# Local attention layers on one core: Gelu in three pieces, and a new order of work on four engines

## The chip, the cores and the metric

The kernel runs on one core of a Trainium2 chip. The metric is the device time of one execution in microseconds; three runs of the kernel before took 2652.13, 2652.89 and 2654.3 us.

## What is computed

Three residual blocks on x of shape (8, 256, 128), each followed by a layer norm: a state-space block, a cross-attention block, and six layers of local attention with a feed-forward part. The change is in the last. One layer, cut to what matters:

```python
def local_attention(q, k, v):            # windows of 32, each sees itself and the one before
    sim = jnp.where(mask, -big, jnp.einsum('bhwie,bhwje->bhwij', bq, bk2) * QK_SCALE)
    return jnp.einsum('bhwij,bhwje->bhwie', jax.nn.softmax(sim, -1), bv2)
def attn_layer(x, Wqkv, qs, ksc, Wo):    # 16 heads of 64
    q, k, v = split(x @ Wqkv)
    q, k = l2norm(q) * qs, l2norm(k) * ksc
    q = q * cos * scale + rotate_half(q) * sin * scale        # k with 1 / scale
    return local_attention(q, k, v) @ Wo
def ffn_layer(x, g, bln, W1, b1, W2, b2):   # 341 wide
    a, gate = jnp.split((layernorm(x) * g + bln) @ W1 + b1, 2, -1)
    return a * gelu(gate, exact) @ W2 + b2
for i in range(6):
    x = attn_layer(shift_tokens(x), ...) + x
    x = ffn_layer(shift_tokens(x), ...) + x
```

shift_tokens moves the second half of the channels down by one token.

## The kernel before

The local layers are in window_layers. A unit is one tile of 128 tokens; two tiles (t = 0 and 1) make one of the 8 sequences, and 6 layers x 8 sequences make 48 items. The work is a software pipeline over slots. Each of the five engine programs calls slot(i, t, stages) with the same list, and within a slot the order of the instructions on each engine is written out by hand. Stages: A projects unit u = 2i + t; B does scores and softmax of the unit before (v); C finishes the attention of the unit two before (wu) and starts its layer norm; D does the gate half of the feed-forward part of item i - 2, E its other half. The loop over i from 2 to 47 runs slot(i, 0, "ABCD") and slot(i, 1, "ABCE"), so that 46 passes of two slots make most of the time; four slots stand ahead of it and four after it. Engines meet through semaphores alone.

In a slot, on the engines (lines of the kernel before):
- **PE**: six projections of 512 columns (L1731), transposes of the qk result in four groups (L1725), scores in two halves of 8 heads (L1668 to L1678), transposes of the probabilities in four groups (L1694), times V (L1715), the output projection (16 matmuls, L1797), the shifted tokens' transpose (L1633), the two W1 halves (L1735; three column chunks each for gate and value) and W2 (L1825). Two banks (psA) take turns for projections and qk transposes: fill n may start when the one two before it is evacuated. Scores have one buffer (psS), so the second half waits until VectorE has subtracted the maximum of the first.
- **ScalarE**: squares of the projections (L1433), copies out of PSUM (L1398 to L1440), the exponentials (L1425), Ln and Exp for the norms (L1482 to L1495), layer-norm scaling (L1448), Gelu of three chunks (L1474). Gelu needs another activation table: a load (charged to L1474) ahead of the three, and one back (L1475).
- **VectorE**: the projections times the rotary tables (L1557), sums of squares (L1566), maximum and subtraction (L1525, L1530), denominators and reciprocal (L1534, L1536), x1 = attention + residual (L1577), the layer norm's statistics of the shifted x1 (L1592, L1595), its normalised rows (L1607), the gated product (L1546), x2 (L1602).
- **GpSimd**: rotation sums (L1358, L1359), the tables (L1349), normalising the probabilities in two halves (L1341), adding a bias (L1380), scaling q and k by their norms (L1366).
- **SyncE** issues the DMAs in its own order. When x1 is written it copies it, shifted, into xsC with two DMAs for t = 0 (128 rows of 64 columns, then 127 rows) and a third of one row for t = 1 (L1291 to L1294); the statistics on VectorE wait for these.

The second half of VectorE's slot reads:

```python
if "B" in stages:
    denominators(v, 0)
    less_maximum(v, 1)
if "A" in stages: ...            # row norms rn
if "E" in stages:
    gated(0)
    gated(1)
if "C" in stages:
    dve.wait_ge(xsC_ready[t], i * (32, 48)[t])
    dve.bn_stats(out=statC[:, :], in_=xsC[:, t, :]).then_inc(dve_chain, 1)
```

## Time and profile before

| | before |
|---|---|
| median of three runs | 2652.89 us |
| profiled execution | 2654.81 us |
| its span | 2653.0 us |
| PE busy | 2395.7 us (90%) |
| VectorE busy | 1932.1 us (73%) |
| ScalarE busy | 1747.1 us (66%) |
| GpSimd busy | 1551.9 us (58%) |
| granted TensorE clock, mean | 0.979 |

The span runs from the first to the last recorded instruction. Busy times are sums over instructions and say nothing on who waits for whom; the order of starts in the timelines does. PE is the name of TensorE's matmuls, DVE of VectorE, ACT of ScalarE, POOL of GpSimd. In a timeline a row with x4 holds four instructions in a row, and [1.19 <-ACT f_kT L1440] says that the engine stood idle 1.19 us before it until that instruction ended.

### The profile page before, as it was taken

To read this page: it belongs to the slowest core of one execution; us is meant where nothing else is said; L and a number is where in the kernel's file an instruction comes from. 1 tells how busy PE (TensorE), PEld (TensorE's weight loads), DVE (VectorE), ACT (ScalarE), POOL (GpSimd) and SP (SyncE) were. 2 spreads that over 40 slices of the span, in tenths; PEclk is the share of its full clock that TensorE was granted. 3 is DMA by queue.
4 is the path that set the end of the run, shared out by engine and by line. 5 is a ranking of instruction groups with operands and counts; after the bars stand their busy time and mean duration, and the time that the engine had idled before them with its cause. 6 is when DMAs were issued, how large, how long until landed. Compare 5 with 4: busy or idle time off the path is not lost.

```text
span 2653.0 us, 62535 instructions
## 1 busy us (share of the span) xinstructions
PE 2395.7 (90%) x22929; PEld 1571.2 (59%) x22929; DVE 1932.1 (73%) x2967; ACT 1747.1 (66%) x3296; POOL 1551.9 (58%) x1359
## 2 busy tenths in 40 slices
PE   6898699996999999999999999999999999999995
PEld 3555366663566666666666666666666666666664
DVE  4899777776777777777777777777777777777773
ACT  5888454443666767767667676676776766767762
POOL 4787523233666666566666666666666666666660
PEclk8999899998999999999999999999999999999996
DMA  2322200000221221222212212222122121221220
...
DMA packets 102906, 140.33 MB, mean 53 GB/s; under 512 B 63040, under 2 KB 63936, under 8 KB 102336
## 3 DMA queue, kind: packets, MB, share of 16 engines
q1 hardware_dynamic: 102848, 139.57, 19.7%
q8 instruction: 34, 0.56, 0.1%
...
## 4 chain that ended last, share of the span: by engine, by line
issue 30%; POOL 26%; PE 11%; DVE 5%; ACT 1%; POOLq 1%; DMA 0%; DVEq 0%; SPq 0%; ACTq 0%
POOL f_qkr L1359 8%; POOL f_qkr L1366 5%; POOL f_Pr L1341 5%; POOL f_qkr L1358 5%; DVE f_m L1557 4%; PE f_psA L1731 4%; PE f_psD L1825 3%; POOL f_tab L1349 2%; PE f_psO L1715 2%; PE f_psP L1694 2%; ACT f_sq L1433 1%; POOL xall L1380 1%; POOLq L1349 1%; POOLq L1380 0%; PE f_psD L1735 0%
## 5 line engine op out<-in xcount | busy, mean ns | idle before, releaser
L1341 POOL TENSOR_TENSOR f_Pr<-f_Pr,f_rden 128x384 f32<-128x384 f32 x384 | 310.4, 829 | 677.2 <-DVE f_rden L1536 677.2
L1557 DVE TENSOR_TENSOR f_m<-f_psA,f_tab 128x1024 f32<-128x1024 f32 x384 | 452.5, 1220 | 245.4 <-ACT f_sq L1433 245.4
L1731 PE MATMUL f_psA<-f_W,f_xT 128*128 (+1 forms) x1152 | 605.1, 618 | 16.4 <-issue 9.6
L1366 POOL TENSOR_TENSOR f_qkr<-f_qkr,f_rn 128x1024 f32<-128x1024 f32 x192 | 360.9, 1899 | 0.3 <-DVE f_rn L1586 0.3
L1433 ACT ACTIVATE f_sq<-f_psA 128x512 f32<-128x512 f32 x384 | 228.8, 596 | 144.7 <-PE f_psA L1731 138.9
L1694 PEld LDWEIGHTS f_psP<-ident,f_Pr 128*96 128x96 f32 x1536 | 166.3, 127 | 265.4 <-POOL f_Pr L1341 198.2
L1408 ACT ACTIVATE f_PT<-f_psP 96x512 f32<-96x512 f32 x384 | 226.7, 590 | 129.0 <-PE f_psP L1694 123.1
L1694 PE MATMUL f_psP<-ident,f_Pr 128*96 128x128 f32 x1536 | 237.7, 278 | 53.2 <-POOL f_Pr L1341 50.8
L1358 POOL TENSOR_TENSOR f_qkr<-f_m 128x512 f32<-128x512 f32 x192 | 244.1, 1271 | 56.8 <-DVE f_m L1557 56.8
L1715 PE MATMUL f_psO<-f_PT,f_V 96*64 96x64 f32 x6144 | 265.3, 229 | 3.3
L1731 PEld LDWEIGHTS f_psA<-f_W,f_xT 128*128 128x128 f32 x1152 | 183.3, 195 | 140.8 <-issue 63.1
L1715 PEld LDWEIGHTS f_psO<-f_PT,f_V 96*64 96x64 f32 x6144 | 212.3, 138 | 67.4 <-issue 51.8
L1725 PE MATMUL f_psA<-ident,f_qkr 128*128 128x128 f32 x1536 | 245.8, 283 | 2.7 <-DVE f_m L1557 1.5
L1359 POOL TENSOR_TENSOR f_qkr<-f_m 128x512 f32<-128x512 f32 x192 | 243.8, 1270 | 0.0
L1525 DVE TENSOR_REDUCE f_mx<-f_psS 128x8 f32<-128x768 f32 x192 | 178.9, 932 | 80.8 <-PE f_psS L1678 80.8
L1534 DVE TENSOR_REDUCE f_den<-f_Pr 128x8 f32<-128x768 f32 x192 | 181.2, 944 | 71.4 <-ACT f_Pr L1425 71.2
L1566 DVE TENSOR_REDUCE f_ssq<-f_sq 128x32 f32<-128x2048 f32 x96 | 218.5, 2276 | 0.0
L790 POOL TENSOR_TENSOR x_Es<-x_E 128x512 f32<-128x512 f32 x64 | 81.0, 1266 | 205.7 <-DVE x_E L893 205.7
L1725 PEld LDWEIGHTS f_psA<-ident,f_qkr 128*128 128x128 f32 x1536 | 169.1, 141 | 41.0 <-issue 2.5
L1530 DVE TENSOR_TENSOR f_Pr<-f_psS,f_mx 128x768 f32<-128x768 f32 x192 | 183.8, 958 | 10.7
L283 POOL TENSOR_TENSOR m_Hs<-m_Hs,m_Cb 128x1024 f32<-128x1024 f32 x64 | 151.2, 2369 | 63.6 <-DVE m_Hs L471 63.6
L1425 ACT ACTIVATE f_Pr<-f_Pr 128x768 f32<-128x768 f32 x192 | 160.8, 838 | 41.4 <-DVE f_Pr L1530 41.4
...
## 6 DMA issues: line engine op xcount, KB each, us to landing
...
```

Of the source, the lines that this page charges most:

```text
L1341: pool.tensor_tensor(pv, pv, rv.unsqueeze(3).broadcast_to([P, 2, 2, KEYS]), ALU.mult).then_inc(Pr_ready[g][j], 1)
L1358: pool.tensor_tensor(qv[:, :, 0, :], mv[:, 0, :, 0, :], mv[:, 1, :, 1, :], ALU.add)
L1359: pool.tensor_tensor(qv[:, :, 1, :], mv[:, 0, :, 1, :], mv[:, 1, :, 0, :], ALU.add).then_inc(rot_done[j], 1)
L1366: pool.tensor_tensor(qv, qv, rn[:, j * H:(j + 1) * H].unsqueeze(2).broadcast_to([P, H, DH]), ALU.mult).then_inc(qkr_ready[j], 1)
L1408: act.activation(PT[:, j, :, :], psP[0:KEYS, :, :], ACT.Copy).then_inc(P_free[g][j], 1)
L1433: act.activation(sq[:, n * 512:(n + 1) * 512], psA[n % 2][:, :], ACT.Square).then_inc(squared[n], 1)
L1557: dve.tensor_tensor(m12[:, j, :, half].rearrange("p m (h d) -> p m h d", d=DH), psA[n % 2][:, :].rearrange("p (h d) -> p h d", d=DH).unsqu ...
L1566: dve.tensor_reduce(ssq[:, :], sq[:, :].rearrange("p (h d) -> p h d", d=DH), axis=AX.X, op=ALU.add).then_inc(ssq_ready, 1)
L1694: ins = pe.transpose(psP[0:KEYS, n, :], Pr[:, g, (h % 2) * 4 + h // 2, :], ident[:, :])
L1715: ins = pe.matmul(psO[(h % 2) * DH:(h % 2) * DH + DH, h // 2, half * HQ:(half + 1) * HQ], V96[:, tile, half, hh_ * DH:(hh_ + 1) * DH], PT[ ...
L1725: ins = pe.transpose(p[:, c * P:(c + 1) * P], qkr[:, q, col:col + P], ident[:, :])
L1731: pe.matmul(psA[n % 2][:, :], xT[:, t, :], weights(i, W_QKV + n * 512, 512), start=True, stop=True).then_inc(A_full[n_fill], 1)
```

## The change

It changes the order in which four engines issue the same work in a slot; SyncE's program is left as it is.
- **ScalarE**: Gelu's table is loaded by an explicit instruction after the second square; its three chunks run apart, after the fourth square, after the first qk copy and after the output copy, and the load back follows the third. The copy of the previous keys goes to the front of the slot. The first exponential moves between the third and fourth qk copies. The second exponential moves behind the second copy of probabilities, and both behind the layer norm's Ln and Exp.
- **VectorE**: maximum and subtraction become two functions, called one after the other. The second pair moves behind the layer norm's statistics, gated products 0 and 1 ahead of these, the row norms rn behind the subtraction, the second denominators to the end of the slot.
- **GpSimd**: the k half is rotated first; the halves of the normalisation stand between the other operations; the q rotation and the tables come after the first two halves.
- **PE**: the W1 groups of the gate and value halves move ahead of the second transposes of the probabilities; the qk transposes and times V alternate in another way; the first scores come before the third qk transposes; the fifth projection moves ahead of the second scores.

The diff, cut:

```diff
         def _(pool):
             pool.wait_ge(setup, 1)
-            def normalise_probs(v, g):
+            def normalise_probs(v, g, j):
                 pool.wait_ge(rden_ready[g], v + 1)
-                for j in range(2):
-
-                    pv = Pr[:, g, :, :].rearrange("p (a c) k -> p a c k", a=2)[:, :, 2 * j:2 * j + 2, :]
-                    rv = rden[:, g, :].rearrange("p (a c) -> p a c", a=2)[:, :, 2 * j:2 * j + 2]
-                    pool.tensor_tensor(pv, pv, rv.unsqueeze(3).broadcast_to([P, 2, 2, KEYS]), ALU.mult).then_inc(Pr_ready[g][j], 1)
+                pv = Pr[:, g, :, :].rearrange("p (a c) k -> p a c k", a=2)[:, :, 2 * j:2 * j + 2, :]
+                rv = rden[:, g, :].rearrange("p (a c) -> p a c", a=2)[:, :, 2 * j:2 * j + 2]
+                pool.tensor_tensor(pv, pv, rv.unsqueeze(3).broadcast_to([P, 2, 2, KEYS]), ALU.mult).then_inc(Pr_ready[g][j], 1)
             def scaled_tables(u, i, t):
...
             def slot(i, t, stages):
                 u, v, wu = i * 2 + t, i * 2 + (t - 1), i * 2 + (t - 2)
                 if "A" in stages:
-                    rotate(u, t, 0)
                     rotate(u, t, 1)
-                    scaled_tables(u + 1, i + t, 1 - t)
-                if "B" in stages:
-                    normalise_probs(v, 0)
+                if "B" in stages:
+                    normalise_probs(v, 0, 0)
                 if "C" in stages:
                     weights_here(pool, i - 1, share_of(W_O))
                     pool.wait_ge(x1_ready, wu + 1)
                     alone(pool, passed)
                     pool.tensor_tensor(tile_of(i - 1, t), x1[:, t, :], weights(i - 1, W_B2, D), ALU.add).then_inc(x1b_ready, 1)
                 if "B" in stages:
-                    normalise_probs(v, 1)
+                    normalise_probs(v, 0, 1)
+                if "A" in stages:
+                    rotate(u, t, 0)
+                    scaled_tables(u + 1, i + t, 1 - t)
+                if "B" in stages:
+                    normalise_probs(v, 1, 0)
                 if "A" in stages:
                     scale(u, t, 0)
+                if "B" in stages:
+                    normalise_probs(v, 1, 1)
+                if "A" in stages:
                     scale(u, t, 1)
             scaled_tables(0, 0, 0)
...
                     dst = kT[:, q, c0:c0 + 4, WIN:WIN + P] if n % 2 else qT[:, q, c0:c0 + 4, :]
                     act.activation(dst, src, ACT.Copy).then_inc(A_free[4 + n], 1)
+                def gate_gelu(c):
+                    if c != 1:
+                        at_least(act, (h01_ready, None, h2_ready)[c], (i - 2) * (2, 0, 1)[c])
+                    src, j = bank_of(c)
+                    if c != 1:
+                        act.wait_ge(gate_full[j], i - 1)
+                    act.activation(ge[0:FC[c], c, :], src[0:FC[c], :], ACT.Gelu, bias=bias_col(3 + c)[0:FC[c], :]).then_inc(ge_ready, 1)
+
+                if "B" in stages and q == 1:
+                    act.activation(kT[:, 1, :, 0:WIN], kT[:, 0, :, P:P + WIN], ACT.Copy).then_inc(kprev_ready, 1)
                 if "A" in stages:
                     square(0)
                 if "D" in stages:
...
                     act.activation(xnT[:, :], psD[0][:, 0:T2], ACT.Identity, bias=weights(i - 2, W_LN + 1, 1), scale=weights(i - 2, W_LN, 1)).then_inc(xnT_ready, 1)
                 if "A" in stages:
                     square(1)
+                if "D" in stages:
+                    act.preload_act_table_set(GELU)
+                if "A" in stages:
+                    square(2)
                 if "C" in stages:
                     evacuate_probs(1, 0)
                 if "A" in stages:
-                    square(2)
-                if "B" in stages and q == 1:
-                    act.activation(kT[:, 1, :, 0:WIN], kT[:, 0, :, P:P + WIN], ACT.Copy).then_inc(kprev_ready, 1)
-                if "A" in stages:
                     square(3)
+                if "D" in stages:
+                    gate_gelu(0)
                 if "C" in stages:
                     evacuate_probs(1, 1)
                 if "B" in stages:
                     evacuate_qk(0)
+                if "D" in stages:
+                    gate_gelu(1)
+                if "B" in stages:
+                    evacuate_qk(1)
                 if "C" in stages:
                     evacuate_out(1)
-                if "B" in stages:
-                    evacuate_qk(1)
                 if "D" in stages:
-                    at_least(act, h01_ready, (i - 2) * 2)
-                    at_least(act, h2_ready, i - 2)
-                    for c in range(3):
-                        src, j = bank_of(c)
-                        if c != 1:
-                            act.wait_ge(gate_full[j], i - 1)
-                        act.activation(ge[0:FC[c], c, :], src[0:FC[c], :], ACT.Gelu, bias=bias_col(3 + c)[0:FC[c], :]).then_inc(ge_ready, 1)
+                    gate_gelu(2)
                     act.preload_act_table_set(LN_EXP)
                 if "B" in stages:
                     evacuate_qk(2)
+                    exponentials(0)
                     evacuate_qk(3)
-                    exponentials(0)
                 if "A" in stages:
                     act.wait_ge(ssq_ready, u + 1)
                     act.activation(lnq[:, :], ssq[:, :], ACT.Ln, bias=consts[:, 0:1], scale=SSQ_SCALE).then_inc(lnq_done, 1)
                     act.wait_ge(lnq_done, u + 1)
                     act.activation(rn0[:, :], lnq[:, :], ACT.Exp, bias=consts[:, 1:2], scale=-0.5).then_inc(rn0_ready, 1)
+                    evacuate_v(0)
+                if "B" in stages:
+                    evacuate_probs(0, 0)
+                if "A" in stages:
                     evacuate_tokens(u + 1, 1 - t)
-                    evacuate_v(0)
-                if "B" in stages:
-                    evacuate_probs(0, 0)
-                    exponentials(1)
-                    evacuate_probs(0, 1)
                 if "C" in stages:
                     act.wait_ge(momC_ready, wu + 1)
                     act.activation(lnC[:, :], momC[:, 1:2], ACT.Ln, bias=eps_col).then_inc(act_chain, 1)
                     act.wait_ge(act_chain, wu + 2)
                     act.activation(rstdC[:, :], lnC[:, :], ACT.Exp, scale=-0.5).then_inc(rstdC_ready, 1)
+                if "B" in stages:
+                    evacuate_probs(0, 1)
+                    exponentials(1)
                 if "A" in stages:
                     evacuate_v(1)
                 if "B" in stages:
...
             dve.tensor_copy(maskb[:, :, :], mask32[:, 1, :].unsqueeze(1).broadcast_to([P, GH // 2, KEYS])).then_inc(setup, 1)
             dve.sem_inc(x2_done, 16)
-            def less_maximum(v, g):
+            def maximum(v, g):
                 dve.wait_ge(S_full[g], v + 1)
                 dve.tensor_reduce(mx[:, g, :].rearrange("p (a c) -> p a c", a=2), S4, axis=AX.X, op=ALU.max).then_inc(mx_done[g], 1)
+
+            def less_maximum(v, g):
                 dve.wait_ge(mx_done[g], v + 1)
                 at_least(dve, P_free[g][1], v)
...
                 if "A" in stages:
                     dve.wait_ge(tab_ready, u + 1)
-                    for n in range(4):
-                        table_products(n)
+                    table_products(0)
+                    table_products(1)
+                    table_products(2)
+                    table_products(3)
                     dve.wait_ge(squared[3], u + 1)
                     dve.tensor_reduce(ssq[:, :], sq[:, :].rearrange("p (h d) -> p h d", d=DH), axis=AX.X, op=ALU.add).then_inc(ssq_ready, 1)
+                if "B" in stages:
+                    maximum(v, 0)
+                    less_maximum(v, 0)
                 if "E" in stages:
                     dve.wait_ge(ge_ready, (i - 1) * 3)
                     gated(2)
-                if "B" in stages:
-                    less_maximum(v, 0)
                 if "C" in stages:
                     dve.wait_ge(wo_full, wu + 1)
...
                     dve.tensor_tensor(x1[:, t, :], psO[:, 0, :], tile_of(i - 1, t), ALU.add).then_inc(x1_ready, 1)
                 if "B" in stages:
                     denominators(v, 0)
-                    less_maximum(v, 1)
-                if "A" in stages:
-                    dve.wait_ge(rn0_ready, u + 1)
-
-                    at_least(dve, qkr_ready[1], u)
-                    dve.tensor_scalar(rn[:, 0:H], rn0[:, 0:H], 1e12, 8.0, ALU.min, ALU.mult)
-                    dve.tensor_scalar(rn[:, H:2 * H], rn0[:, H:2 * H], 1e12, None, ALU.min).then_inc(rn_ready, 1)
                 if "E" in stages:
+                    dve.wait_ge(ge_ready, (i - 1) * 3)
                     gated(0)
                     gated(1)
                 if "C" in stages:
...
                     alone(dve, passed)
                     dve.bn_aggr(out=momC[:, :], in_=statC[:, :]).then_inc(momC_ready, 1)
                 if "B" in stages:
-                    denominators(v, 1)
+                    maximum(v, 1)
+                    less_maximum(v, 1)
+                if "A" in stages:
+                    dve.wait_ge(rn0_ready, u + 1)
+
+                    at_least(dve, qkr_ready[1], u)
+                    dve.tensor_scalar(rn[:, 0:H], rn0[:, 0:H], 1e12, 8.0, ALU.min, ALU.mult)
+                    dve.tensor_scalar(rn[:, H:2 * H], rn0[:, H:2 * H], 1e12, None, ALU.min).then_inc(rn_ready, 1)
                 if "E" in stages:
                     dve.wait_ge(w2_full, i - 1)
                     dve.wait_ge(x1b_ready, (i - 1) * 2)
...
                     at_least(dve, xn_full, i - 1)
                     dve.tensor_scalar(hatC[:, t, :], xsC[:, t, :], momC[:, 0:1], rstdC[:, :], ALU.subtract, ALU.mult).then_inc(hatC_ready, 1)
+                if "B" in stages:
+                    denominators(v, 1)
             slots(dve, slot)
...
                     ins.then_inc(xn_full, 1)
                 if "A" in stages:
                     project(1)
-                if "D" in stages:
-                    pe.wait_ge(w1_loaded, (i - 1) * 16)
-
-                    pe.wait_ge(xnT_ready, i - 1)
-                    w1(1, 2, gate_full)
                 if "E" in stages:
-
                     pe.wait_ge(ge_ready, (i - 2) * 3 + 2)
                     w1(0, 0, a_full)
                     w1(0, 1, a_full)
+                if "D" in stages:
+                    pe.wait_ge(w1_loaded, (i - 1) * 16)
+
+                    pe.wait_ge(xnT_ready, i - 1)
+                    w1(1, 2, gate_full)
                 if "C" in stages:
                     transpose_probs(1, 0)
                 if "A" in stages:
                     project(2)
                     project(3)
-                if "C" in stages:
-                    transpose_probs(1, 1)
-                    times_v(1, 0)
-                if "B" in stages:
-                    pe.wait_ge(qkr_ready[0], v + 1)
-                    transpose_qk(0)
-                if "C" in stages:
-                    times_v(1, 1)
-                if "B" in stages:
-                    pe.wait_ge(qkr_ready[1], v + 1)
-                    transpose_qk(1)
                 if "E" in stages:
                     pe.wait_ge(ge_ready, (i - 1) * 3)
                     w1(0, 2, a_full)
                 if "D" in stages:
-
+                    pe.wait_ge(w1_loaded, (i - 1) * 16)
+
+                    pe.wait_ge(xnT_ready, i - 1)
                     at_least(pe, h01_ready, (i - 2) * 2)
                     w1(1, 0, gate_full)
                     w1(1, 1, gate_full)
-                if "B" in stages:
+                if "C" in stages:
+                    transpose_probs(1, 1)
+                if "B" in stages:
+                    pe.wait_ge(qkr_ready[0], v + 1)
+                    transpose_qk(0)
+                if "C" in stages:
+                    times_v(1, 0)
+                if "B" in stages:
+                    pe.wait_ge(qkr_ready[1], v + 1)
+                    transpose_qk(1)
+                if "C" in stages:
+                    times_v(1, 1)
+                if "B" in stages:
+                    scores(0)
                     transpose_qk(2)
-                    scores(0)
-                    transpose_qk(3)
                 if "C" in stages:
                     weights_here(pe, i - 1, share_of(W_2))
...
                         ins = pe.matmul(psO[:, 0, :], oT[:, t, c, :], weights(i - 1, W_O + c * D, D), start=(c == 0), stop=(c == CH - 1))
                     ins.then_inc(wo_full, 1)
                 if "B" in stages:
+                    transpose_qk(3)
+                if "A" in stages:
+                    project(4)
+                if "B" in stages:
                     scores(1)
                 if "A" in stages:
...
                     if "E" in stages:
                         pe.wait_ge(h2_ready, i - 1)
                     transpose_tokens(u + 1, i + t, 1 - t)
-                    project(4)
                 if "B" in stages:
                     transpose_probs(0, 0)
                 if "A" in stages:
```

## Rows read from the trace of the kernel before

**Rows 1.** One line, 700 to 1100 us: the layer-norm scaling, once per pass.
```profile
L1448 ACT ACTIVATE f_xnT<-f_psD,f_W x10: 563/564/565, 704.0 to 1072.4; 128x256 f32<-128x256 f32 x10
```

**Rows 2.** Groups of lines, 650 to 2600 us: Gelu's table load.
```profile
L1474 ACT ACT_TABLE_LOAD x47 | 60.3, 1283 | 15.9 <-PE f_psD L1735 15.9
```

**Rows 3.** Timeline of PE, one pass: start, duration, line, operation, [idle before].
```profile
1524.03 2.05 PE L1731 MATMUL f_psA<-f_W,f_xT 128*128 x4
...
1525.92 0.60 PE L1694 MATMUL f_psP<-ident,f_Pr 128*96 128x128 f32 x4
...
1527.72 0.69 PE L1715 MATMUL f_psO<-f_PT,f_V 96*64 96x64 f32 x16
...
1528.34 0.66 PE L1725 MATMUL f_psA<-ident,f_qkr 128*128 128x128 f32 x4
...
1528.83 1.03 PE L1735 MATMUL f_psD<-f_xnT,f_W 128*128 128x256 f32 x4
...
1529.69 0.60 PE L1725 MATMUL f_psA<-ident,f_qkr 128*128 128x128 f32 x4
...
1530.23 0.34 PE L1668 MATMUL f_psS<-f_maskb,f_same_row 64*128 64x384 bf16 x2
...
1534.95 0.34 PE L1668 MATMUL f_psS<-f_maskb,f_same_row 64*128 64x384 bf16 x2 [1.19 <-ACT f_kT L1440]
...
1544.32 2.26 PE L1731 MATMUL f_psA<-f_W,f_xT 128*128 x4
```

**Rows 4.** Timeline of ACT, the same pass.
```profile
1521.74 0.60 ACT L1433 ACTIVATE f_sq<-f_psA 128x512 f32<-128x512 f32 x1 [0.73 <-PE f_psA L1731]
...
1525.58 0.41 ACT L1456 ACTIVATE f_kT<-f_kT 128x256 f32<-128x256 f32 x1
...
1529.03 0.60 ACT L1440 ACTIVATE f_kT<-f_psA 128x512 f32<-128x512 f32 x1
...
1534.26 0.59 ACT L1440 ACTIVATE f_kT<-f_psA 128x512 f32<-128x512 f32 x1
...
1540.74 0.58 ACT L1417 ACTIVATE f_Vt<-f_psA 128x512 f32<-128x512 f32 x1
...
1541.22 0.59 ACT L1421 ACTIVATE f_oT<-f_psO 128x512 f32<-128x512 f32 x1
...
1542.31 0.60 ACT L1433 ACTIVATE f_sq<-f_psA 128x512 f32<-128x512 f32 x1 [0.50 <-PE f_psA L1731]
...
1553.46 0.84 ACT L1425 ACTIVATE f_Pr<-f_Pr 128x768 f32<-128x768 f32 x1 [0.84 <-DVE f_Pr L1530]
```

**Rows 5.** Timeline of DVE, the same pass.
```profile
1534.16 0.29 DVE L1577 TENSOR_TENSOR f_x<-f_psO,xall 128x128 f32<-128x128 f32 x1 [0.67 <-PE f_psO L1797]
...
1536.72 0.91 DVE L1525 TENSOR_REDUCE f_mx<-f_psS 128x8 f32<-128x768 f32 x1
...
1537.66 0.96 DVE L1530 TENSOR_TENSOR f_Pr<-f_psS,f_mx 128x768 f32<-128x768 f32 x1
...
1558.55 0.29 DVE L1592 BATCH_NORM_STATS2 f_statC<-f_xsC 128x6 f32<-128x128 f32 x1
...
1559.10 0.92 DVE L1534 TENSOR_REDUCE f_den<-f_Pr 128x8 f32<-128x768 f32 x1
```

**Rows 6.** Timeline of DVE, 674 to 706 us, before the loop.
```profile
677.50 0.29 DVE L1577 TENSOR_TENSOR f_x<-f_psO,xall 128x128 f32<-128x128 f32 x1 [0.50 <-PE f_psO L1797]
...
681.78 0.29 DVE L1592 BATCH_NORM_STATS2 f_statC<-f_xsC 128x6 f32<-128x128 f32 x1 [0.51 <-DMA f_xsC<-f_x]
...
696.14 0.29 DVE L1577 TENSOR_TENSOR f_x<-f_psO,xall 128x128 f32<-128x128 f32 x1 [0.49 <-PE f_psO L1797]
...
700.57 0.29 DVE L1592 BATCH_NORM_STATS2 f_statC<-f_xsC 128x6 f32<-128x128 f32 x1 [0.64 <-DMA f_xsC<-f_x]
```

**Rows 7.** Timeline of POOL, the pass of rows 3.
```profile
1519.43 1.62 POOL L1341 TENSOR_TENSOR f_Pr<-f_Pr,f_rden 128x384 f32<-128x384 f32 x2 [2.75 <-DVE f_rden L1536]
...
1521.00 3.76 POOL L1366 TENSOR_TENSOR f_qkr<-f_qkr,f_rn 128x1024 f32<-128x1024 f32 x2
```

23 lines of the change are left out of this document (12 added, 11 removed).

## The prediction

> **What bounds the kernel now.** I read the page's busy shares first (in the table above: PE 90%, everything else 58 to 73%), then the list of waits, then the timelines of the four engines over one pass of the loop, since the change only reorders work and its price must be read as distances between starts. The layer-norm scaling runs once per pass, so its ten starts give the period: (1072.4 - 704.0) / 9 = 40.93 us [rows 1]; 46 passes are 1883 us of the span, and the change touches little else. In a pass PE stands still in a few places. The largest is the second block of scores: it waits 1.19 us for a copy that ScalarE makes late [rows 3], because two table loads of 1.28 us [rows 2] and three Gelus sit in one piece in front of it. The reader should see that nearly everything else on PE runs end to start.
>
> **What the edits give.** Taking the Gelus apart and loading the table early fills ScalarE's idle time; the number of loads stays two a pass. The first load now falls between the second and third squares. Its cover: the third square needs the third projection, which starts 2.29 us after the first square (1524.03 - 1521.74) and takes about 1 us more; the first square, the scaling (0.56) and the second square end some 1.7 us after that start, so 1.6 us are free for 1.28 [rows 1 to 4]. If that cover were gone, the square would be late by the difference only, and the row sums behind it have slack until the first maximum. The copies of the third and fourth transposed blocks come after the second load, but PE has the output projection (16 matmuls) in between, so the 1.19 us wait goes. That is worth at most 46 x 1.19 = 55 us, and with PE's other small waits some 60 to 90 us. GpSimd's halves of the normalisation, the swapped rotations and PE's moved groups issue the same instructions as before; I cost them at nothing as long as they aren't on the chain below.
>
> **What the edits cost.** On VectorE, the layer-norm statistics of the shifted x1 rows (L1592) now stand ahead of the second maximum (L1525) and subtraction (L1530). They wait for the DMAs that SyncE issues once x1 is written. Today four other instructions and the row norms lie in between, and the loop shows no wait for it. But the two slots ahead of the loop show the landing laid bare: from the start of x1 to the start of the statistics 681.78 - 677.50 = 4.28 us in the one slot, 700.57 - 696.14 = 4.43 us in the other, both ended by the DMA [rows 6]. In the new order only the first denominators (0.92 us [rows 5] and a short reciprocal) and, in every second slot, two gated products cover this. So VectorE idles some 2 to 3 us per slot, and behind it are queued the second maximum, subtraction and denominators; ScalarE's second exponential waits for them, and behind that exponential stand, in ScalarE's queue, the copy of V (frees the bank of PE's second projection), the copy of the output, and the first square of the next slot. SyncE's DMAs and their order are unchanged, so the landing time should be too. The Trainium skill speaks against this edit: "DMA: Bandwidth & Descriptors", Rules for kernel authors, wants a DMA issued early and its semaphore waited for late.
>
> **The new chain, walked through both slots.** P is the start of PE's third projection; all distances are start to start.
> Slot t=0:
> - third and fourth projection 1.89 (1525.92 - 1524.03), the two gate matmul groups moved up 0.86 (1529.69 - 1528.83), then transposed probabilities, first qk transposes and one block times V 1.80 (1527.72 - 1525.92; the same three kinds as in the new order) [rows 3]: 4.55
> - second qk transposes to their copy 0.69 (1529.03 - 1528.34), the copy 0.60, hand-over to the scores 0.10 (1534.95 - 1534.26 - 0.59) [rows 3, 4]: 5.94
> - first scores to x1, with the qk transposes and the output projection in between as before, 3.93 (1534.16 - 1530.23) [rows 3, 5]: 9.87
> - landing 4.28 [rows 6]: 14.15
> - statistics to next instruction 0.55, maximum 0.94, subtraction 0.96 [rows 5]: 16.60, which I call S.
> - exponential 0.84, less the 0.1 by which the next instruction starts before its end (1541.22 against 1540.74 + 0.58); copy of V 0.48; copy of the output 0.59 - 0.1 [rows 4]: 18.31
> - first square to next P, 2.01 (1544.32 - 1542.31) [rows 3, 4]: 20.32.
> Slot t=1 differs thus: third and fourth projection 2.10, since the row of 1544.32 is 2.26 long against 2.05; one gate group, 0.43; landing 4.43; S is at 16.53. After it the key copy of the next slot (0.41 - 0.1) comes ahead of the square, and from the square to P it is 2.29 (1524.03 - 1521.74), because the layer-norm scaling and a gate group stand in between [rows 3, 4]. Sum 20.84.
> A pass is 41.16 us against 40.93: +0.23, times 46 = +11 us. The two slots ahead of the loop run the same chain and today take 18.64 us from x1 to x1 (696.14 - 677.50) [rows 6]; by the sum above without the gate groups it is 19.5 to 19.7 (20.32 less 0.86), so about +1 each; after the loop one slot has this chain again, and I put it at +2. Together +15 us. The profiled execution took 2654.81 us (span 2653.0), 1.9 over the median of the three runs, 2652.89; put on the median, 2668 us. So PE loses its 1.19 us wait and gets a wait of about 1 us in each slot, at the second projection.
>
> I checked the other chain, GpSimd's: from S the exponential 0.84, the denominators with reciprocal and hand-overs 1.3 (0.92 of it in rows 5, the rest my estimate), then half a normalisation 0.8, a scale 1.88, a half 0.8, a scale 1.88 (of 1.62 and 3.76 for two) [rows 7] end at S + 7.5 to 8.0, while the second qk transposes want them at S + 8.1 (t=1) or 8.9 (t=0). It fits, by a few tenths.
>
> **Bounds.** The landing is the largest unknown: in the loop it lies at or below 4.42 us (1558.55 and an x1 at the same place), unseen below that. From below no row bounds it, but a gain ends where PE has no wait left (rival 1). I take the bare values, the only rows that show it. Each 0.1 us on it is 0.2 us per pass, 9 us in all. Some twenty distances were added, each good to 0.05: about 0.3 us per pass, 14 us. About ±5 us (0.2%) is what a measurement can tell from no change.
>
> **Rivals.**
> 1. Faster: the landing doesn't bind in the loop. If the data is there 0.8 us sooner than in rows 6, each slot is 0.8 us shorter, which is about what PE then waits at its second projection, so that sooner still gains nothing. The pass is 41.16 - 1.6 = 39.6 us, 46 x 1.37 = 63 us less than now, with a little lost at the ends: 2593 us. For it: the loop of before shows no wait at this place, and 4.42 us is only a bound from above. Against it: both slots that show the landing have 4.3 and 4.4. It decides from about 0.2 us shorter. Chance 0.26. Beside it stand two statements of the Trainium skill, "DMA: Bandwidth & Descriptors": by "Anatomy of one DMA" a fixed cost of about 2 us, which I estimate to give some 0.8 us less than the rows from x1 to the data; by "Why a DMA increments its semaphore by 16 and not by 1", 127 rows from SyncE go through a single DMA engine, the shape of the second transfer here, which would fit the longer landing. The trace bears out the longer one; which cause it has no run here shows.
> 2. Nothing measurable: the sum is right but the terms are 0.1 to 0.3 us per pass too high, and gap and wait cancel: 2648 to 2658. Chance 0.17.
> 3. Much slower: GpSimd's chain binds. If the last denominators come 1 us later than I have them (in t=1 they stand behind x2, which waits for the second feed-forward matmuls), the second scale misses the transposes by about 0.5 us per slot: +46 us, 2715. Against it: the few tenths of slack above. With it I count that the compiler would put further table loads around squares and copies (1.28 us each). Chance 0.12.
> The forecast, a small loss, has 0.45.
>
> **How the numbers follow.** 2668 us is the likeliest case, whose own range is 2658 to 2690. The range has to reach into rival 1 and the lower part of rival 3: 2600 to 2695. Slower 0.56, same 0.17, faster 0.27.
>
> **What would show it.** Right: VectorE waits for the DMA of x1 about 2 to 3 us in each slot (some 200 us over the loop) where there was none; PE's second projection waits about 0.5 to 1 us for the copy of V; the wait of the second scores for the copy after Gelu is gone; two table loads a pass still, the first hardly delaying the third square; period near 41.2. Wrong: a landing under 4 us, a third product that stalls on GpSimd, a period under 40.6 or above 41.8.

## The result, and the profile after

The changed kernel takes 2665.2 us (median of 5 runs, 2664.39 to 2668.07) against 2652.13 (5 runs, 2650.64 to 2654.3): ratio 1.0051, 95% interval 1.0036 to 1.0066, a small loss of 13 us. The profiled execution has a span of 2666.3 us against 2653.0.

First the busy shares and the period of the loop, the one from the page, the other from the layer-norm scaling's line (min/median/max ns, first and last start):

```profile
PE 2410.3 (90%) x22929; PEld 1570.1 (59%) x22929; DVE 1908.7 (72%) x2967; ACT 1705.5 (64%) x3296; POOL 1550.0 (58%) x1359
```

```profile
L1463 ACT ACTIVATE f_xnT<-f_psD,f_W x44: 575/577/581, 707.0 to 2477.1; 128x256 f32<-128x256 f32 x44
```

The pass is (2477.1 - 707.0) / 43 = 41.17 us, where [rows 1] gave 40.93. ScalarE has a little less to do (its share was 66%), and PE isn't any less loaded: the shares say nothing of a cause. The waits of 650 to 2610 us do (engine, what, line, what it waited for: us in total, times, longest):

```profile
DVE f_statC L1606 <- DMA f_xsC<-f_x: 241.9, 94, 2.9
ACT f_Pr L1430 <- DVE f_Pr L1547: 141.5, 189, 0.8
...
ACT f_lnC L1505 <- DVE f_momC L1609: 113.2, 94, 1.3
...
PEld f_psA L1754 <- ACT f_Vt L1422: 58.6, 48, 1.2
...
PE f_psO L1738 <- ACT f_PT L1413: 46.5, 48, 1.0
...
PE f_psA L1754 <- ACT f_Vt L1422: 19.5, 48, 0.4
...
PE f_psS L1691 <- ACT f_kT L1445: 0.8, 1, 0.8
```

The last line is the wait of [rows 3]: 1.19 us in each pass before, once in the whole stretch now. The first is new: VectorE stands still for the DMA of x1 in each of 94 slots, 2.57 us on average. The lines between are what hangs on it: ScalarE waits for the subtraction (the second line counts both exponentials of a slot; the second one alone waits 0.82 us) and for the statistics, and PE waits for ScalarE's copies of the probabilities and of V. PEld is PE's weight load, which overlaps the matmuls; what PE itself loses is in the lines that begin with PE. One slot (t = 0) on VectorE shows it, to be read against [rows 5, 6]:

```profile
1541.83 0.29 DVE L1597 TENSOR_TENSOR f_x<-f_psO,xall 128x128 f32<-128x128 f32 x1 [0.66 <-PE f_psO L1821]
1542.08 0.95 DVE L1551 TENSOR_REDUCE f_den<-f_Pr 128x8 f32<-128x768 f32 x1
...
1546.13 0.29 DVE L1606 BATCH_NORM_STATS2 f_statC<-f_xsC 128x6 f32<-128x128 f32 x1 [2.85 <-DMA f_xsC<-f_x]
...
1546.68 0.92 DVE L1540 TENSOR_REDUCE f_mx<-f_psS 128x8 f32<-128x768 f32 x1
1547.63 0.96 DVE L1547 TENSOR_TENSOR f_Pr<-f_psS,f_mx 128x768 f32<-128x768 f32 x1
```

and on ScalarE, first around the table load, then after the wait, against [rows 4]:

```profile
1531.45 1.28 ACT L1467 ACT_TABLE_LOAD   x1
1533.14 0.60 ACT L1438 ACTIVATE f_sq<-f_psA 128x512 f32<-128x512 f32 x1 [0.41 <-PE f_psA L1754]
...
1548.63 0.84 ACT L1430 ACTIVATE f_Pr<-f_Pr 128x768 f32<-128x768 f32 x1 [0.82 <-DVE f_Pr L1547]
1549.38 0.58 ACT L1422 ACTIVATE f_Vt<-f_psA 128x512 f32<-128x512 f32 x1
```

and on PE, from the third projection of this slot to that of the next, against [rows 3]:

```profile
1532.00 2.24 PE L1754 MATMUL f_psA<-f_W,f_xT 128*128 x4
...
1547.86 0.69 PE L1738 MATMUL f_psO<-f_PT,f_V 96*64 96x64 f32 x16 [0.97 <-ACT f_PT L1413]
...
1550.01 1.13 PE L1754 MATMUL f_psA<-f_W,f_xT 128*128 x2 [0.41 <-ACT f_Vt L1422]
...
1552.34 1.13 PE L1754 MATMUL f_psA<-f_W,f_xT 128*128 x2
```

The reader should follow one thread: x1 at 1541.83, its data 4.30 us later, subtraction over at 1548.59, exponential 1548.63, copy of V 1549.38, PE's second projection 1550.01. ScalarE's queue goes on from there, with the copy of the output at 1549.85 and the first square at 1550.33, and PE's third projection starts at 1552.34.

### The profile page after: what moved, and what is told of

Same layout as the page of the kernel before. It is cut to its first block and busy times, and to the rows that moved or that the text cites. A ratio compares the mean times of both kernels' runs of the same rounds, so it can differ in the third digit from the quotient of the medians.

```text
span 2666.3 us, 62725 instructions
## 1 busy us (share of the span) xinstructions
PE 2410.3 (90%) x22929; PEld 1570.1 (59%) x22929; DVE 1908.7 (72%) x2967; ACT 1705.5 (64%) x3296; POOL 1550.0 (58%) x1359
## 5 line engine op out<-in xcount | busy, mean ns | idle before, releaser
L1340 POOL TENSOR_TENSOR f_Pr<-f_Pr,f_rden 128x384 f32<-128x384 f32 x384 | 318.4, 829 | 660.7 <-DVE f_rden L1553 660.7
L1754 PE MATMUL f_psA<-f_W,f_xT 128*128 (+1 forms) x1152 | 626.5, 627 | 36.7 <-ACT f_Vt L1422 19.5
L1754 PEld LDWEIGHTS f_psA<-f_W,f_xT 128*128 128x128 f32 x1152 | 173.8, 190 | 181.3 <-ACT f_Vt L1422 58.8
L1606 DVE BATCH_NORM_STATS2 f_statC<-f_xsC 128x6 f32<-128x128 f32 x96 | 28.3, 294 | 248.1 <-DMA f_xsC<-f_x 248.1
```

The lines of the kernel that those rows point to most:

```text
L1340: pool.tensor_tensor(pv, pv, rv.unsqueeze(3).broadcast_to([P, 2, 2, KEYS]), ALU.mult).then_inc(Pr_ready[g][j], 1)
L1754: pe.matmul(psA[n % 2][:, :], xT[:, t, :], weights(i, W_QKV + n * 512, 512), start=True, stop=True).then_inc(A_full[n_fill], 1)
```

## The experiments

What was to be told apart: whether the place of the statistics in VectorE's queue alone gives the gain of the Gelu split back, why the data of x1 takes 4.3 us, and whether the rest of the new order matters. Each label is one kernel; "before" is run beside it each time (2653 to 2655 us).

### The statistics moved behind the second subtraction, in four forms

**e1_stats_after_max**: VectorE alone.

```diff
                     gated(1)
-                if "C" in stages:
-                    dve.wait_ge(xsC_ready[t], i * (32, 48)[t])
-                    dve.bn_stats(out=statC[:, :], in_=xsC[:, t, :]).then_inc(dve_chain, 1)
...
                 if "B" in stages:
                     maximum(v, 1)
                     less_maximum(v, 1)
...
                     dve.tensor_scalar(rn[:, H:2 * H], rn0[:, H:2 * H], 1e12, None, ALU.min).then_inc(rn_ready, 1)
+                if "C" in stages:
+                    dve.wait_ge(xsC_ready[t], i * (32, 48)[t])
+                    dve.bn_stats(out=statC[:, :], in_=xsC[:, t, :]).then_inc(dve_chain, 1)
...
```

> The changed kernel with one edit on VectorE: the layer norm's statistics stand behind the second maximum, subtraction and row norms again. Theory (the wait for x1's DMAs holds the second subtraction, and by it the chain to the next slot's squares): the second maximum starts right after the first denominators, about 2 to 3 us earlier. But ScalarE still has Ln and Exp of the layer norm, which wait for the statistics, ahead of the second copy of probabilities and the second exponential; so only part of the wait goes: about 1 us per pass, 2620 us (2605 to 2635). Rival (the wait is slack; PE's new order or GpSimd's chain sets the pass): within 0.2% of the changed kernel, 2660 to 2670.

Measured: 2686.02 us (4 runs, 2673.69 to 2694.05), ratio 1.0115 (1.0081 to 1.0148). A miss, and by the sign. The waits for the DMA are gone, but the statistics come later than before, not sooner. The trace is that of the fastest of the four, 2673.69 us, so it shows less than half of the median's loss. The timelines of VectorE, GpSimd and ScalarE in one slot of this kernel, a fence for each:

```profile
1523.18 0.29 DVE L1597 TENSOR_TENSOR f_x<-f_psO,xall 128x128 f32<-128x128 f32 x1 [0.32 <-PE f_psO L1821]
...
1527.16 0.73 DVE L1611 TENSOR_SCALAR f_rn<-f_rn 128x16 f32<-128x16 f32 x1
1527.81 1.30 DVE L1612 TENSOR_SCALAR f_rn<-f_rn 128x16 f32<-128x16 f32 x1
1529.03 0.28 DVE L1615 BATCH_NORM_STATS2 f_statC<-f_xsC 128x6 f32<-128x128 f32 x1
```

```profile
1526.59 1.27 POOL L1357 TENSOR_TENSOR f_qkr<-f_m 128x512 f32<-128x512 f32 x1
1527.82 1.26 POOL L1358 TENSOR_TENSOR f_qkr<-f_m 128x512 f32<-128x512 f32 x1
```

```profile
1529.68 0.29 ACT L1505 ACTIVATE f_lnC<-f_momC,eps 128x1 f32<-128x1 f32 x1 [2.71 <-DVE f_momC L1618]
```

Two things are to be seen. The two row norms, 16 columns each, last 0.73 and 1.30 us, and they end at 1527.89 and 1529.11, within 0.03 us of the ends of GpSimd's two rotations (1527.86 and 1529.08). So the statistics start 5.85 us after x1 in this slot (t = 1), and 4.75 us in the other (1503.17 to 1507.92), against 4.43 and 4.30 in the changed kernel. And the layer norm's logarithm stands in ScalarE's queue ahead of the copy of the probabilities and the second exponential, so a late statistic holds those up just as a late subtraction did.

**e2_stats_and_ln_after**: the same, and on ScalarE that logarithm and its exponential behind the second exponentials.

```diff
+                if "B" in stages:
+                    evacuate_probs(0, 1)
+                    exponentials(1)
                 if "C" in stages:
                     act.wait_ge(momC_ready, wu + 1)
...
-                if "B" in stages:
-                    evacuate_probs(0, 1)
-                    exponentials(1)
```

> The changed kernel with two edits: the statistics behind the second subtraction and row norms on VectorE, and on ScalarE Ln and Exp of the layer norm behind the second exponential. Theory: nothing on the softmax path waits for the DMAs any more; the pass falls to 39.0 to 39.6 us and the time to about 2590 us (2575 to 2610), below the kernel before, because PE's 1.19 us wait for the copy after Gelu is gone as well. Rival (PE's order or GpSimd's chain sets the pass): 2660 to 2670.

Measured: 2593.61 us, ratio 0.9767 (0.9749 to 0.9785). A hit: 72 us less than the changed kernel, and faster than the kernel before. With the pair out of the way nobody waits for the slow row norms; the pass:

```profile
L1463 ACT ACTIVATE f_xnT<-f_psD,f_W x46: 564/564/577, 705.3 to 2483.4; 128x256 f32<-128x256 f32 x46
```

that is (2483.4 - 705.3) / 45 = 39.51 us.

**e5_stats_between**: the statistics directly behind the subtraction, ahead of the row norms; ScalarE as changed.

```diff
+                if "B" in stages:
+                    maximum(v, 1)
+                    less_maximum(v, 1)
                 if "C" in stages:
                     dve.wait_ge(xsC_ready[t], i * (32, 48)[t])
...
-                if "B" in stages:
-                    maximum(v, 1)
-                    less_maximum(v, 1)
                 if "A" in stages:
                     dve.wait_ge(rn0_ready, u + 1)
```

> The changed kernel with the statistics between the second subtraction and the row norms on VectorE; ScalarE as in the change, so it differs from e1 only in that the two small row-norm instructions (128x16) come after the statistics and not before. In e1 they took 777 and 453 ns where they take 164 and 167 ns in the changed kernel, and GpSimd was rotating meanwhile. Theory A (a VectorE instruction of this kind waits until GpSimd's running instruction ends, which pushed the statistics and with them ScalarE's Ln, second copy and second exponential): the statistics start 4.3 to 4.4 us after x1 again, the second exponential about 0.8 us earlier than in the change, 2620 us (2605 to 2640), while the row norms stay long but hold nobody. Theory B (e1 was slow because the layer norm's Ln stands ahead on ScalarE, whatever the row norms do): like e1, 2675 to 2695.

Measured: 2608.92 us, ratio 0.9834 (0.9818 to 0.985), as theory A had it. One place further up than in e1, and 77 us less; so VectorE's order alone, with ScalarE's as changed, gives back 56 of the 72 us of e2. The row norms are slow here too, again until GpSimd's instruction is over (1524.46 against 1524.42), but only the statistics had to be in time (VectorE, then GpSimd):

```profile
1522.80 0.29 DVE L1609 BATCH_NORM_STATS2 f_statC<-f_xsC 128x6 f32<-128x128 f32 x1 [0.30 <-DMA f_xsC<-f_x]
...
1523.36 1.10 DVE L1617 TENSOR_SCALAR f_rn<-f_rn 128x16 f32<-128x16 f32 x1
```

```profile
1523.17 1.25 POOL L1358 TENSOR_TENSOR f_qkr<-f_m 128x512 f32<-128x512 f32 x1
```

**e11_row_norms_early**: the kernel of e1, with the row norms worked out ahead of the first exponentials (ScalarE) and ahead of x1 (VectorE), where GpSimd is idle.

```diff
                     evacuate_qk(2)
-                    exponentials(0)
-                    evacuate_qk(3)
...
                     act.activation(rn0[:, :], lnq[:, :], ACT.Exp, bias=consts[:, 1:2], scale=-0.5).then_inc(rn0_ready, 1)
+                if "B" in stages:
+                    exponentials(0)
+                    evacuate_qk(3)
...
+                if "A" in stages:
+                    dve.wait_ge(rn0_ready, u + 1)
+
+                    at_least(dve, qkr_ready[1], u)
+                    dve.tensor_scalar(rn[:, 0:H], rn0[:, 0:H], 1e12, 8.0, ALU.min, ALU.mult)
+                    dve.tensor_scalar(rn[:, H:2 * H], rn0[:, H:2 * H], 1e12, None, ALU.min).then_inc(rn_ready, 1)
                 if "C" in stages:
                     dve.wait_ge(wo_full, wu + 1)
...
```

> The kernel of the experiment with the statistics behind the second maximum and subtraction (2686 us, row norms of 0.4 to 1.3 us ahead of them), with one edit: the row norms of the heads are worked out earlier, on ScalarE ahead of the first exponentials and on VectorE ahead of x1, where GpSimd stands idle. Theory (VectorE's small instructions wait for the GpSimd instruction that runs beside them): the row norms take 0.16 to 0.17 us each, the statistics come at x1 + 4.3 to 4.4 us, and the kernel takes 2605 us (2590 to 2620). Rival (they are slow for a reason of their own, or the position of the statistics alone costs): they stay at 0.4 us or more, 2670 to 2700 us.

Measured: 2610.84 us, ratio 0.9844 (0.9828 to 0.986). As the theory has it, with the statistics 4.30 us after x1 (1518.77 to 1523.07): the groups of the two row norms (busy time, mean ns of one) of e1 and of this kernel are

```profile
L1611 DVE TENSOR_SCALAR f_rn<-f_rn 128x16 f32<-128x16 f32 x92 | 71.1, 773 | 0.0
L1612 DVE TENSOR_SCALAR f_rn<-f_rn 128x16 f32<-128x16 f32 x92 | 39.9, 434 | 0.0
```

```profile
L1598 DVE TENSOR_SCALAR f_rn<-f_rn 128x16 f32<-128x16 f32 x95 | 15.9, 168 | 5.9 <-ACT f_rn L1495 0.2
L1599 DVE TENSOR_SCALAR f_rn<-f_rn 128x16 f32<-128x16 f32 x95 | 15.8, 167 | 0.0
```

The same two instructions on the same data take 0.17 us where GpSimd stands idle and up to 1.3 where it works. The move also takes their Ln and Exp out of ScalarE's queue ahead of V's copy, which this run doesn't tell apart; that the row norms shrank is direct.

**e7_den_first**: e2 with the second denominators ahead of x2 and the normalised rows, and ScalarE's copy of V ahead of the logarithm.

```diff
+                if "B" in stages:
+                    denominators(v, 1)
                 if "E" in stages:
                     dve.wait_ge(w2_full, i - 1)
...
-                if "B" in stages:
-                    denominators(v, 1)
...
                     exponentials(1)
+                if "A" in stages:
+                    evacuate_v(1)
                 if "C" in stages:
                     act.wait_ge(momC_ready, wu + 1)
...
-                if "A" in stages:
-                    evacuate_v(1)
```

> e2 with two more moves: on VectorE the second denominators ahead of x2 and the normalised rows, on ScalarE the layer norm's Ln and Exp behind the second copy of V. Theory: in e2 PE has only small waits left, 2.0 us per pass in all; these moves bring the second half's normalisation 0.7 to 1.5 us earlier and the second copy of V 0.4 us earlier, and take away PE's wait for each, some 0.2 to 0.4 us per pass: 2580 us (2570 to 2592). Rival (the pass of e2 is set by PE's own instructions and the first table product): no change, 2588 to 2598.

Measured: 2595.78 us, ratio 0.9788 (0.9772 to 0.9805), no gain over e2, as the rival had it. ScalarE's copy of V no longer holds PE (7.0 us in e2), but the normalised rows are now late in the slot that has x2, behind which the weight load of their transposes waits:

```profile
PEld f_psD L1773 <- DVE xall L1625: 34.6, 34, 1.0
```

PE's own wait for these rows is 8.4 us, where it was 4.5 in e2.

### The landing of x1

**e4_dma_swapped**: the changed kernel with the 127-row DMA issued ahead of the 128-row one.

```diff
-                    sp.dma_start(xsC[:, t, 0:64], x1[:, t, 0:64]).then_inc(xsC_ready[t], 16)
                     sp.dma_start(xsC[1:P, t, 64:D], x1[0:P - 1, t, 64:D]).then_inc(xsC_ready[t], 16)
+                    sp.dma_start(xsC[:, t, 0:64], x1[:, t, 0:64]).then_inc(xsC_ready[t], 16)
```

> The changed kernel with one edit on SyncE: of the two DMAs from x1 the one of 127 rows is issued first, the one of 128 rows second. Theory (the 127 rows take longer to land than 128, since they go through fewer DMA engines): from x1 to the statistics 3.7 us in place of 4.3 in slots t=0; in slots t=1 a third DMA of one row is issued last as before and should still set it, 4.4 us. Per pass 0.5 us less, about 2640 us (2635 to 2650). Rival (the last DMA issued lands about 2.8 us after its issue ends, whatever its shape): no change, 2662 to 2669.

Measured: 2626.7 us, ratio 0.9899 (0.9884 to 0.9913). That is 8 us below the expected range. From x1 to the statistics it is 3.94 us for t = 0 (1526.75 to 1530.69), where 3.7 was expected, and 4.07 for t = 1 (1546.61 to 1550.68), where no gain was expected: 4.4. So a slot gains 0.36 us in both cases. The third transfer, of one row, is issued behind the other two here as before, and moving up the one of 127 rows gains all the same; so it was the one of 127 rows that ended last, not the third.

**e6_dma_unshifted**: the changed kernel with the second DMA on 128 unshifted rows and the third left out. It leaves out the token shift ahead of the feed-forward part.

```diff
-                    sp.dma_start(xsC[1:P, t, 64:D], x1[0:P - 1, t, 64:D]).then_inc(xsC_ready[t], 16)
-                    if t == 1:
-                        sp.dma_start(xsC[0:1, 1, 64:D], x1[P - 1:P, 0, 64:D]).then_inc(xsC_ready[t], 16)
+                    sp.dma_start(xsC[:, t, 64:D], x1[:, t, 64:D]).then_inc(xsC_ready[t], 16)
...
-                    dve.wait_ge(xsC_ready[t], i * (32, 48)[t])
+                    dve.wait_ge(xsC_ready[t], i * 32)
...
```

> The changed kernel without the token shift ahead of the feed-forward part: the second DMA from x1 moves all 128 rows of the upper 64 columns to the same rows, and the third DMA of slots t=1 is left out. Theory (127 rows go through fewer DMA engines and land later): from x1 to the statistics about 3.6 us in both slots in place of 4.3 and 4.4, some 0.7 us per slot, 1.4 us per pass, 2600 us (2590 to 2615). Rival (the last DMA's landing does not depend on the 127 rows): 4.3 us in both slots, t=1 gains 0.1, 2655 to 2662.

Measured: 2582.21 us, ratio 0.9733 (0.9717 to 0.9749), 8 us below the expected range, with the statistics where the change put them:

```profile
1547.25 0.29 DVE L1594 TENSOR_TENSOR f_x<-f_psO,xall 128x128 f32<-128x128 f32 x1 [0.67 <-PE f_psO L1818]
...
1550.01 0.29 DVE L1603 BATCH_NORM_STATS2 f_statC<-f_xsC 128x6 f32<-128x128 f32 x1 [1.32 <-DMA f_xsC<-f_x]
```

2.76 us instead of 4.30 with the same number of issues: one row less costs 1.5 us of landing here, if it isn't the shift itself. Counted from the start of the issue, the profile gives 1.8 us as the median landing of these DMAs of 128 rows. The one of 127 rows takes 3.4 us in the changed kernel, from its issue at 1542.72 to the statistics at 1546.13.

**e9_dma_split**: the changed kernel with the 127 rows in two DMAs, the shift kept.

```diff
-                    sp.dma_start(xsC[1:P, t, 64:D], x1[0:P - 1, t, 64:D]).then_inc(xsC_ready[t], 16)
+                    sp.dma_start(xsC[1:113, t, 64:D], x1[0:112, t, 64:D]).then_inc(xsC_ready[t], 16)
+                    sp.dma_start(xsC[113:P, t, 64:D], x1[112:P - 1, t, 64:D]).then_inc(xsC_ready[t], 16)
...
-                    dve.wait_ge(xsC_ready[t], i * (32, 48)[t])
+                    dve.wait_ge(xsC_ready[t], i * (48, 64)[t])
```

> The changed kernel with one edit: the DMA of the 127 shifted rows of x1 is issued as two, one of 112 rows and one of 15; same result. Theory (the 127-row transfer is slow because of its row count): the data comes about 3.4 us after the start of x1 with three issues and about 4.0 us with four, against 4.3 and 4.4; a pass is about 1.3 us shorter and the kernel takes 2605 us (2595 to 2620). Rival (the cost lies in the shifted rows, however many): 4.3 us or more, and one more issue: 2665 to 2700 us.

Measured: 2612.34 us, ratio 0.9848 (0.9831 to 0.9864), with

```profile
1518.20 0.29 DVE L1598 TENSOR_TENSOR f_x<-f_psO,xall 128x128 f32<-128x128 f32 x1 [0.66 <-PE f_psO L1822]
...
1521.74 0.29 DVE L1607 BATCH_NORM_STATS2 f_statC<-f_xsC 128x6 f32<-128x128 f32 x1 [2.09 <-DMA f_xsC<-f_x]
...
1537.67 0.29 DVE L1598 TENSOR_TENSOR f_x<-f_psO,xall 128x128 f32<-128x128 f32 x1 [0.32 <-PE f_psO L1822]
...
1541.76 0.29 DVE L1607 BATCH_NORM_STATS2 f_statC<-f_xsC 128x6 f32<-128x128 f32 x1 [1.95 <-DMA f_xsC<-f_x]
```

3.54 us with one issue more, and 4.09 with four. The profile's median landings, from the start of the issue, are 1.8 us for the 128 unshifted rows, 1.8 for the 112 shifted ones, 2.0 for the 15 and 1.6 for the single row. The shifted rows land as soon as the unshifted, so it is the number of rows in one DMA that costs, not the shift. What is left of the 3.54 us is mostly the time to issue three DMAs: the third is issued at 1519.73, 1.53 us after x1.

### The Gelu split without the rest, and the rest without the split

**e12_before_gelu_only**: the kernel before, with Gelu in three pieces (load behind the second square, pieces behind the fourth square, the first qk copy and the second qk copy; the expectation has the first behind the third square) and PE's gate group for the first piece right behind the fourth projection.

```diff
+                if "D" in stages:
+                    act.preload_act_table_set(GELU)
...
+                if "D" in stages:
+                    gate_gelu(0)
...
+                if "D" in stages:
+                    gate_gelu(1)
...
-                    for c in range(3):
-                        src, j = bank_of(c)
...
+                    gate_gelu(2)
...
+                if "D" in stages:
+                    at_least(pe, h01_ready, (i - 2) * 2)
+                    w1(1, 0, gate_full)
+                    w1(1, 1, gate_full)
...
```

> The kernel of before with the Gelu part of the change alone: ScalarE's Gelu in three pieces (table load behind the second square, first piece behind the third square, second behind the copy of the third projection's block, third in the old place), and PE's gate group for the first piece moved behind the fourth projection; nothing else moved, the statistics where they were. Theory (the split removes PE's 1.19 us wait, and the placing of the statistics is what the full change gives back): a pass of about 39.7 us, 2600 us (2588 to 2625). Rival (the split needs the rest of the new order): 2645 to 2660 us.

Measured: 2609.72 us, ratio 0.9836 (0.9819 to 0.9852): the split alone gives 44 us (the kernel before took 2654.03 beside it), and the rest of the change takes 55 back. Pass and waits of this kernel:

```profile
L1457 ACT ACTIVATE f_xnT<-f_psD,f_W x45: 564/564/566, 702.5 to 2468.8; 128x256 f32<-128x256 f32 x45
```

```profile
PE f_psS L1677 <- issue: 21.1, 49, 0.4
...
DVE f_statC L1601 <- DMA f_xsC<-f_x: 32.3, 48, 0.7
```

The pass is 40.14 us, 0.4 over what was expected, and the first of the waits has that size: in t = 0 PE now stands still 0.44 us ahead of the first scores (they start at 1513.67). The profile names nothing that ends the wait ("issue"), but ScalarE's copy of the second qk block, behind the copy of the output in its queue, ends at 1513.57, and the gate group that used to stand between is gone from that place. PE also waits 0.54 us in each slot for GpSimd's normalised probabilities. That isn't the difference, since the kernel before has it too (50.8 us in 650 to 2610 us); the whole change nearly removes it (3.5 us). The landing is at the edge even here: 0.7 us of wait in the slot t = 0.

**e8_gelu_one_piece**: e2 with Gelu in one piece again, both table loads around it, behind the output copy.

```diff
-                if "D" in stages:
-                    act.preload_act_table_set(GELU)
...
-                if "D" in stages:
-                    gate_gelu(0)
...
-                if "D" in stages:
-                    gate_gelu(1)
...
-                    gate_gelu(2)
+                    act.preload_act_table_set(GELU)
+                    for c in range(3):
+                        gate_gelu(c)
```

> e2 with Gelu in one piece again: both table loads and the three chunks between the copy of the output and the third qk copy, PE's order as in the change. Theory (the split is worth what it takes off the third qk copy, the first exponential and the fourth copy): the third copy about 2 us later than in e2, PE's fifth projection waits for it about 0.9 us and the slot t=0 grows by 1.2 us: 2649 us (2630 to 2665), so that without the split the new order of the other work gains next to nothing over the kernel before. Rival (the split is hidden; the gain of e2 comes from the other moves): 2590 to 2600.

Measured: 2682.0 us, ratio 1.0109 (1.0092 to 1.0125), more than expected: in the new order the split is worth 88 us, since there PE waits each pass for a qk copy behind Gelu

```profile
1549.06 1.12 PE L1750 MATMUL f_psA<-f_W,f_xT 128*128 x2 [1.11 <-ACT f_qT L1445]
```

and more for V's copy (30.8 us in the stretch as PE counts it against 7.0 in e2).

**e3_before_stats_early**: the kernel before, with the statistics directly behind the first denominators.

```diff
                     denominators(v, 0)
+                if "C" in stages:
+                    dve.wait_ge(xsC_ready[t], i * (32, 48)[t])
+                    dve.bn_stats(out=statC[:, :], in_=xsC[:, t, :]).then_inc(dve_chain, 1)
...
+                if "B" in stages:
                     less_maximum(v, 1)
```

> The kernel before with one edit on VectorE: the layer norm's statistics (with their wait for the DMAs) right behind the first denominators, ahead of the second maximum. Theory: the same wait of 2.5 to 3 us per slot appears, and in this kernel's ScalarE order the second exponential is also ahead of the second copy of probabilities, so PE's times V and the next slot's first projection stand behind it: about 22.4 us per slot, 44.8 us per pass, 2830 us (2780 to 2850). Rival (the wait is slack): 2650 to 2660.

Measured: 3036.66 us, ratio 1.144 (1.1423 to 1.1456), 200 us over what was expected. One slot t = 0 in three, counted between third projections, is as worked out (22.14 us against 22.4, 1544.13 to 1566.27). The two others are 23.5 and 24.1 us, and the slots t = 1 are 25.2 to 26.4: in this order the gated products of t = 1 stand behind the statistics, and PE's W2 needs them. PE, then VectorE, then the granted clock in three stretches (us, PE, PEld, DVE, ACT and POOL busy, clock as a share of full speed, DMA share, GB/s):

```profile
1536.97 1.82 PE L1826 MATMUL f_psD<-f_W,f_hT 128*128 x12 [3.38 <-issue]
...
1539.77 2.02 PE L1732 MATMUL f_psA<-f_W,f_xT 128*128 x2
```

```profile
1533.01 0.29 DVE L1582 BATCH_NORM_STATS2 f_statC<-f_xsC 128x6 f32<-128x128 f32 x1 [3.04 <-DMA f_xsC<-f_x]
...
1539.54 1.77 DVE L1608 TENSOR_SCALAR f_hatC<-f_xsC,f_momC,f_rstdC 128x128 f32<-128x128 f32 x1
```

```profile
1533.50:1537.00 3.50, 0.12 (x5) 0.04 (x1) 3.40 (x8) 1.39 (x3) 0.00 (x0) 1.00 0.00 0
1537.00:1540.00 3.00, 3.00 (x29) 2.66 (x30) 1.44 (x4) 0.92 (x4) 2.24 (x3) 0.70 0.66 178
1540.00:1545.00 5.00, 4.66 (x14) 1.85 (x14) 3.67 (x3) 2.73 (x5) 3.09 (x2) 0.84 0.69 191
```

The wait of 3.38 us has a second price: after a stretch in which PE was busy 0.12 of 3.5 us, the granted clock averages 0.70 and 0.84, so part of that time ran at 1.2 and part at 2.4 GHz, and a pair of projections takes 2.02 us instead of 1.02. In two of three passes such a slow stretch also follows PE's wait of 1.9 us in t = 0, and four projections take 3.1 to 3.7 us there instead of 1.98; from 1514 to 1518 us the clock is 0.58. The normalised rows (1.77 us) run beside GpSimd's scaling. So this place of the statistics costs 382 us in the old order. The new one has the gated products ahead of the statistics, and all of it beyond the Gelu split costs 55 us (next to e12, above).

### All of it together

**e10_combined**: the changed kernel with the split DMA (e9), the row norms early and the statistics behind the subtraction (e11), the logarithm behind the second exponentials (e2; in t = 0 also behind V's copy), and in t = 0 the second denominators ahead of the normalised rows.

> The changed kernel with the findings together: the shifted DMA as 112 and 15 rows; on VectorE the statistics behind the second maximum and subtraction, the row norms ahead of x1, where GpSimd stands idle; on ScalarE the layer-norm's logarithm and exponential behind the second exponentials (ahead of the copy of V in one slot, behind it in the other); the second denominators ahead of the normalised rows in one slot. Theory (each removes a wait of its own): 2578 us (2565 to 2590). Rival (PE has no wait left that they touch, after the move of the statistics): as that kernel, 2588 to 2600 us.

Measured: 2573.99 us (2571.93 to 2575.14), ratio 0.9698 (0.9682 to 0.9714): 3.0% faster than the kernel before. Its pass and the largest waits that PE itself has left:

```profile
L1470 ACT ACTIVATE f_xnT<-f_psD,f_W x46: 564/564/577, 706.8 to 2474.2; 128x256 f32<-128x256 f32 x46
```

```profile
PE f_psD L1768 <- ACT f_xnT L1470: 17.3, 48, 0.9
PE f_psP L1727 <- POOL f_Pr L1341: 10.3, 51, 1.1
PE f_psA L1764 <- issue: 10.0, 45, 0.3
```

The pass is 39.28 us, and none of PE's own waits is worth more than 0.4 us in it. From 700 to 2500 us PE is busy 1742 of 1800 us (1673 before, 1679 after the change): what is left is matmuls.

## Why the prediction was right, step by step

The forecast of 2668 us with a small loss was right for its reason: the Gelu split takes a wait away, the early statistics put another in its place. The steps:
- **The cover of the first table load.** Right. The third square starts 0.41 us after the load has ended, released by PE.
- **The 1.19 us wait goes.** Right (0.8 us once instead of 54.9 in 47), and e12 gives the worth of the split: 44 us with nothing else moved, within the bound of 55, since 0.44 of the 1.19 us comes back at the first scores.
- **The landing laid bare.** Taken as 4.28 and 4.43 us, measured 4.30 and, in the other slot, 4.43 (1520.97 to 1525.40). VectorE's wait was put at some 200 us and is 241.9: 2.3 us in one slot and 2.85 in the other.
- **The chain.** Slot t = 0: S at P + 16.60, measured 16.59; next P 20.32, measured 20.34. Slot t = 1: S at 16.53, measured 16.59 (1511.26 to 1527.85); next P 20.84, measured 20.74 (from the first square to P it is 2.11 us, put at 2.29). The pass 41.16, on average 41.17. Loop: +0.24 x 46 = 11 us as forecast; the ends cost 2.3 where 4 were put.
- **What PE waits for.** Put at 0.5 to 1 us per slot for V's copy. In t = 0 it is 0.41, with 0.97 more for the copy of the probabilities, which the working left out: in ScalarE's queue that copy stands behind the logarithm, and so behind the statistics too. It changes no end, since the same statistics hold up the exponential. In t = 1 no wait of PE for V's copy shows at all (the profile counts 48 of them in 94 slots): there W2 and the transposes of the normalised rows stand in between. The delay reaches the next P all the same, through ScalarE's queue. So "about 1 us in each slot" held for t = 0 alone. Also the account of what PE gains was short: beside the 54.9 us for the qk copy, its wait for GpSimd's probabilities went from 50.8 to 3.5 us. All of PE's own waits from 650 to 2610 us add up to about 142 us before and 111 after, though the pass is longer; PE counts as busy some 0.35 us more per pass (1673 and 1679 of 1800 us) for the same matmuls, whose ends are modelled. So the sum of the waits has the wrong sign here, and the chain of starts, on which the forecast was built, has the right one.
- **e1's miss** does not come from this working: its expectation counted ScalarE's logarithm. It missed because the stretched row norms made the statistics late. With them out of the way e5 and e11 take 2609 and 2611 us, where 2605 to 2635 was expected of e1.
- **GpSimd's chain.** It ends 7.52 us after S (1535.37), in the forecast 7.5 to 8.0; PE's second transposes start at 8.67. In the other slot it ends at 7.52 too, and the transposes start at 8.15. The room is 0.6 us and 1.15, more than the few tenths of the forecast.
- **Rival 1** (2593 us if the landing came 0.8 us sooner) did not come about, but its mechanism is real: e9 takes 0.76 us off one landing and 0.34 off the other and gives 53 us, and e6 with 1.5 and more takes 83. It also ends about where the working had it end, at 0.8 us per slot: e6 takes 3.3 us off the two landings of a pass (1.54, and 1.75 in the slot that also loses its third DMA: 1526.78 to 1529.46), but only 1.6 off the pass (39.57 us).
- **Rival 2**, nothing measurable, is excluded by the interval.

The two statements of the Trainium skill that stood beside rival 1 can now be weighed. "DMA: Bandwidth & Descriptors", section "Anatomy of one DMA", gives its fixed cost of about 2 us for DMAs issued from GpSimd, while those of x1 are issued from SyncE. Here the pieces of 128, 112, 15 and 1 rows land 1.6 to 2.0 us after the start of their issue, near that figure, and the one of 127 rows in 3.4. The same page of the Trainium skill, section "Why a DMA increments its semaphore by 16 and not by 1", has a DMA use the largest number of engines, up to 16, that divides its rows: 127 rows go through one, 112 through 16, 15 through 15. The traces agree in what they show (4.30 us with 127 rows, 2.76 with 128, 3.54 with 112 + 15); which engines carried the rows no view here shows. The rule of the Trainium skill to wait late for a DMA ("DMA: Bandwidth & Descriptors", Rules for kernel authors) was right for this change, by e2, e5 and e11.
